# First 512 tokens of the output phase normalised during the last attention group, through a staging tile into a buffer that outlives the phase

## The chip, the cores and the metric

The kernel runs on one core of a Trainium2 chip. The metric is the device time of one execution in microseconds (us), lower is better. Engines: TensorE (PE, with PEld for its weight loads), VectorE (DVE), ScalarE (ACT), GpSimd (POOL) and SyncE (SP), which here only issues DMAs.

## What is computed

The reference, cut to what matters (x is 2 x 2048 x 1024, 32 query heads and 8 key heads of 32, causal):

```python
xn = _layernorm(x)
q, k, v = heads(xn @ Wq.T), heads(xn @ Wk.T), heads(xn @ Wv.T)
q, k = rope(q), rope(k)
scores = einsum('bhgtd,bhkd->bhgtk', q, k) / sqrt(32)
attn = softmax(where(causal, scores, min))
s = (attn @ v) @ Wo.T
g = silu(xn @ (qw * sw).T + bias)
out = x + s * g
```

## The kernel before, in words

The work goes through four stages, each a block of instructions in which the engines meet at the end. Preparation turns the weights into pairs of fp16 tiles (a high part and a rest). Phase A (phase_a) normalises x, multiplies by Wq, Wk, Wv and qw in 8 blocks of 512 tokens, and stores query and key pairs, values and the gate in device memory. Its VectorE steps at L491 to L499 rotate the queries, split them into high part (L498) and rest (L499); GpSimd adds the gate's bias at L431.

Phase B (phase_b) is the attention. It has 16 groups: 8 key heads times 2 sequences, group g being head g // 2 of sequence g % 2. A group has four query blocks (qb) of 512 tokens and 40 tiles of 128 keys by 4 heads. The order of TensorE's work within a group is written out by hand in TENSOR_ORDER, and group_schedule turns it into one list of items for all engines, from which each engine takes its own: "score" (TensorE L1107, then the exponential on ScalarE, L997), "max" (TensorE L1094, then VectorE's row maximum, L1033 or L1036), "values" (L1122), "sum" (L1143), "tile" (GpSimd: masks of the diagonal tiles, L943; adds of two tiles into one, L964; an adding DMA, L970), "evac" (ScalarE copies the values and the sums out of PSUM, L1006 and L1009), "store" (SyncE stores the raw context of a query block in device memory, L909, and gathers the row sums, L911), "invert" (VectorE's reciprocal of the sums, L1074), "inverse" (SyncE stores the reciprocals, L916) and "shift" (the maxima as extra rows of the queries, sent by SyncE at L900). The maxima run 118 items ahead of the scores, so the last group has 42 maxima left when its scores begin, and none after its 14th tile. Every engine works through its items in order and waits on semaphores with constant values; over_groups hands each group's items to the engines.

Phase C (phase_c) is the output phase: 8 blocks (nb) of 512 tokens. For each block and each head g, load_unit on SyncE loads a unit: the context (L1183, 256 KB) and the reciprocals spread over 32 partitions each (L1182, 256 KB). A unit's product is made by VectorE (scale_unit, L1212), its fp16 high part by ScalarE (high_unit, L1250), its rest by VectorE (rest_unit, L1216), all into the buffer cx, which has one half for even and one for odd blocks. TensorE (L1203) then computes 8 groups of 24 matmuls a block (4 token tiles t times 2 halves; 8 heads times three pairs of parts) in a ring of four PSUM banks. Only the first group of a block waits, head by head, for the rests. VectorE takes each group out of PSUM, times the gate (L1236), and adds x for each token tile (L1240); then it makes two units of the next block. ScalarE's queue stores the result of the tile (L1264) and loads the gate and x rows of the next block (L1254, L1255). load_unit of block nb waits for the rest of the same head in block nb - 1, as that frees the staging tiles craw and inv. For block 0 SyncE loads all eight units at the phase's start, and VectorE, ScalarE make them one after the other ahead of everything else.

## Time and profile before

| what | us |
| --- | --- |
| median of 3 runs (3050.61 to 3053.33) | 3050.87 |
| the profiled execution | 3052.13 |
| its span, from the first to the last instruction | 3050.3 |
| TensorE busy (94% of the span) | 2872.4 |
| VectorE busy (74%) | 2268.7 |
| ScalarE busy (57%) | 1725.5 |
| GpSimd busy (43%) | 1313.9 |

All rows come from the one profiled execution; times in them count from the start of its span. Phase B ends at about 2657 us, phase C is the rest. The mean granted clock of TensorE is 0.962 of full speed, where 1.00 is 2.4 GHz and 0.50 is 1.2 GHz.

### The profile page before, as it was taken

The page shows a single profiled execution, that of the slowest core. Times are in us where ns is not written, and L with a number is a line of the kernel's source. Part 1 is how long each engine was busy: PE and PEld are TensorE (multiplying, and loading weights), DVE is VectorE, ACT ScalarE, POOL GpSimd, SP SyncE. Part 2 cuts the span into 40 slices and gives each one's busy share as a digit, 9 for nine tenths or more (in the row PEclk, how much of TensorE's full clock was granted, in tenths as well). Part 3 has the DMA queues.
Part 4 walks back from the last instruction along what each step waited for, and adds up shares of the span by engine and source line. Part 5 has one row for each costly group of instructions (what it writes and reads, how often), then busy time and mean ns, then how long its engine had stood idle before and what let it go on. Part 6 is the DMA issues. An engine that isn't in the chain of part 4 may idle for free. (4 is left out here: it accounts for less than half of the span.)

```text
span 3050.3 us, 84056 instructions
## 1 busy us (share of the span) xinstructions
PE 2872.4 (94%) x34400; PEld 1344.1 (44%) x34400; DVE 2268.7 (74%) x5407; ACT 1725.5 (57%) x3092; POOL 1313.9 (43%) x1211
## 2 busy tenths in 40 slices
PE   4699999999969999999999999999999999669999
PEld 4355555555423444444444444444444444224444
DVE  7677777777459988988888888888888987034443
ACT  3232323222214898889889888987988898611110
POOL 1011111111103686677668667766866776600000
PEclk7799999999967999999999999999999999879999
DMA  6231322322250534443453444345344433567773
GB/s 248 80 105 53 98 85 83 100 77 66 63 149 6 115 79 94 102 93 70 98 125 72 95 98 93 70 98 122 73 98 98 93 71 71 131 200 242 243 240 137
DMA packets 187399, 330.62 MB, mean 108 GB/s; under 512 B 71936, under 2 KB 116992, under 8 KB 174464
## 3 DMA queue, kind: packets, MB, share of 16 engines
q1 hardware_dynamic: 159360, 174.11, 19.1%
q0 software_dynamic: 13824, 100.67, 16.6%
q10 hardware_dynamic: 13824, 50.34, 4.8%
q8 instruction: 281, 4.60, 0.6%
q14 instruction: 110, 0.90, 0.1%
HBM read 143.13 MB, written 80.22 MB: 73 GB/s over the span
## 5 line engine op out<-in xcount | busy, mean ns | idle before, releaser
L997 ACT ACTIVATE prob<-p_sc,exp_scale 128x512 f32<-128x512 f32 (+3 forms) x2560 | 1391.5, 633 | 267.7 <-PE p_sc L1107 255.3
L1033 DVE TENSOR_REDUCE mpart<-p_max 128x1 f32<-128x512 f32 x1536 | 957.6, 682 | 106.3 <-PE p_max L1094 101.8
L1094 PE MATMUL p_max<-ks,qs 96*32 96x512 f16 (+3 forms) x10240 | 858.7, 358 | 35.6 <-DMA qs<-q_pairs 20.2
L1107 PE MATMUL p_sc<-qs,ks 98*32 98x512 f16 (+3 forms) x10240 | 846.9, 349 | 9.8 <-ACT prob L997 7.1
L1122 PE MATMUL p_val<-prob,vs 128*32 128x512 f32 (+3 forms) x5120 | 585.6, 530 | 4.8 <-POOL prob L943 3.6
L1036 DVE CUSTOM_DVE_ANT_0 p_max<-p_max,future 128x128 f32<-128x128 f32 (+3 forms) x1024 | 478.7, 514 | 95.5 <-PE p_max L1094 92.9
L964 POOL TENSOR_TENSOR total<-prob 128x512 f32<-128x512 f32 x384 | 478.9, 1282 | 132.6 <-ACT prob L997 128.0
L964 POOL TENSOR_TENSOR psum<-prob 128x512 f32<-128x512 f32 x384 | 492.8, 1423 | 41.5 <-DMA total<-psum 32.0
L1094 PEld LDWEIGHTS p_max<-ks,qs 96*32 96x32 f16 x10240 | 286.8, 96 | 493.0 <-DVE mpart L1033 236.6
L1107 PEld LDWEIGHTS p_sc<-qs,ks 98*32 98x32 f16 x10240 | 286.8, 95 | 408.6 <-ACT prob L997 261.5
L657 PE MATMUL acc<-xt,w_qkv 128*128 128x512 f16 x1920 | 429.1, 380 | 1.2 <-ACT xt L581 1.2
L431 POOL TENSOR_TENSOR z<-z,bias 128x512 f32<-128x512 f32 x64 | 97.7, 1531 | 693.9 <-ACT z L628 693.9
L1203 PE MATMUL out_acc<-w_out,cx 128*128 128x512 f16 x1536 | 341.8, 384 | 51.4 <-DVE cx L1216 50.8
L943 POOL TENSOR_SCALAR_AFFINE_SELECT prob<-prob 128x512 f32<-128x512 f32 x256 | 170.1, 711 | 367.7 <-ACT prob L997 367.7
L657 PEld LDWEIGHTS acc<-xt,w_qkv 128*128 128x128 f16 x1920 | 187.4, 98 | 222.3 <-issue 4.5
L1203 PEld LDWEIGHTS out_acc<-w_out,cx 128*128 128x128 f16 x1536 | 149.4, 99 | 243.6 <-DVE cx L1216 66.1
L663 PE MATMUL acc<-w_gate,xt 128*128 128x512 f16 x1024 | 230.2, 379 | 0.0
L1250 ACT ACTIVATE cx<-craw_in 128x512 f16<-128x512 f32 x64 | 37.2, 622 | 317.4 <-DVE craw_in L1212 262.3
L491 DVE TENSOR_TENSOR qcos<-qraw,cs 128x512 f32<-128x512 f32 x80 | 62.9, 786 | 183.8 <-ACT qraw L621 183.3
L1122 PEld LDWEIGHTS p_val<-prob,vs 128*32 128x32 f32 x5120 | 152.6, 110 | 72.5 <-issue 15.5
L1143 PE MATMUL p_sum<-prob,ones 128*32 128x512 f32 (+3 forms) x2048 | 175.6, 432 | 0.0
L621 ACT ACTIVATE qraw<-acc 128x512 f32<-128x512 f32 x80 | 47.5, 594 | 218.2 <-PE acc L657 218.2
(100 smaller groups left out, 1943.3 us busy)
## 6 DMA issues: line engine op xcount, KB each, us to landing
total<-psum POOLq DMA_DIRECT2D x96, 1024.0 KB, 7.7
qs<-q_pairs SPq DMA_DIRECT2D x192, 128.0 KB, 4.1
xin<-in_x SPq DMA_DIRECT2D x32, 512.0 KB, 4.0
q_pairs<-pair SPq DMA_DIRECT2D x64, 256.0 KB, 2.9
gate<-gout SPq DMA_DIRECT2D x64, 256.0 KB, 2.2
contexts<-craw SPq DMA_DIRECT2D x64, 256.0 KB, 2.2
gin<-gate ACTq DMA_DIRECT2D x32, 512.0 KB, 6.5
inv_in<-sum_inverses SPq DMA_DIRECT2D x64, 256.0 KB
```

Of the source, the lines that this page charges most:

```text
L657: last = nc.tensor.matmul(out, lhsT, rhs, start=(n == 0), stop=(n == len(order) - 1))
L663: return nc.tensor.matmul(out, xt[:, u, a, j, t * P:(t + 1) * P], wf[:, b, j, half * TB:(half + 1) * TB], start=ends.get("start", False), ...
L943: nc.gpsimd.affine_select(out=part, in_=part, compare_op=ALU.is_ge, fill=0.0, base=0, pattern=[[0, G], [1, P]], channel_multiplier=-1).the ...
L964: nc.gpsimd.tensor_tensor(out, prob[:, (step - 1) % P_GEN, h, :], prob[:, slot, h, :], ALU.add).then_inc(tile_added, 1)
L997: nc.scalar.activation(prob[:, step % P_GEN, h, o:TB], p_sc[n % S_BANKS][:, o:TB], ACT.Exp, scale=c["exp_scale"][:, 0:1]).then_inc(exp_don ...
L1033: nc.vector.reduce_max(into, bank[:, 0:TB], AX.X).then_inc(max_taken, 1)
L1036: nc.vector.tensor_tensor_reduce(out=bank[:, 0:width], in0=bank[:, 0:width], in1=future[:, TB - width:TB], scale=1.0, scalar=LOWEST, op0=A ...
L1094: ins = nc.tensor.matmul(p_max[n % M_BANKS][w:w + DH, 0:width], qs[u][0:KD, qb, h, t * P + w:t * P + w + DH], ks[u][0:KD, cb * TB:cb * TB ...
L1107: ins = nc.tensor.matmul(p_sc[n % S_BANKS][w:w + DH, o:TB], ks[u][0:KS, kt * P + w:kt * P + w + DH], qs[u][0:KS, qb, h, o:TB], start=True, ...
L1122: ins = nc.tensor.matmul(p_val[h * DH:(h + 1) * DH, o:TB], vs[u][:, kt, :], prob[:, step % P_GEN, h, o:TB], start=(kt == 0), stop=(kt == T ...
L1143: ins = nc.tensor.matmul(p_sum[h * DH:(h + 1) * DH, o:TB], c["ones"][:, :], src, start=(kt == 0), stop=(kt == TT * (qb + 1) - 1))
L1203: ins = nc.tensor.matmul(bank[:, :], cx[:, u, a, g, t * P:(t + 1) * P], wo[:, b, g, half * TB:(half + 1) * TB], start=(m == 0), stop=(m == ...
```

## The change

In the last attention group (group 15) the items "first_load" and "first_scale" are put into the list after certain tiles: load k after tile 4(k + 1), scale k after tile 4(k + 1) + 2, for the heads k = 0 to 7. SyncE loads the context and reciprocals of head k, tokens 0 to 511 of the first sequence, into two staging tiles of one unit (cfirst, ifirst), after it has waited for those stores and for the rest of unit k - 1. VectorE then makes the product, the fp16 high part and the rest into cx_first, which is allocated ahead of phase B and lives through phase C. In phase C block 0 has no unit loads and no unit steps; TensorE doesn't wait for rests in it, and the unit loads of block 1 have nothing to wait for. The counts of the semaphores are one block less.

```diff
@@ -835,6 +835,7 @@
         sraw = sb("sraw", [P, 2, TB], F32)
         sums_in = sb("sums_in", [P, 2, G * TB // P], F32)
         rsum = sb("rsum", [P, 2, G * TB // P], F32)
+        cfirst, ifirst = sb("cfirst", [P, TB], F32), sb("ifirst", [P, TB], F32)
         p_max = [ps(f"p_max{i}", [P, TB], F32) for i in range(M_BANKS)]
         p_sc = [ps(f"p_sc{i}", [P, TB], F32) for i in range(S_BANKS)]
         p_val = ps("p_val", [P, TB], F32)
@@ -852,6 +853,8 @@
         inverse_stored = [sem(f"inverse_stored{s}") for s in range(2)]
         merged = [sem(f"merged{s}") for s in range(2)]
         ctx_stored = [sem(f"ctx_stored{s}") for s in range(2)]
+        first_in, first_scaled = sem("first_in"), sem("first_scaled")
+        first_high, first_rest = sem("first_high"), sem("first_rest")
         block = stack.enter_context(nc.Block())
 
         sc_ring = Ring(S_BANKS, B * N_S)
@@ -865,7 +868,21 @@
         def over_groups(body):
 
             for g in range(-1, NGROUP + 1):
-                body([(g + off, *item) for off, *item in sched if 0 <= g + off < NGROUP])
+                items = [(g + off, *item) for off, *item in sched if 0 <= g + off < NGROUP]
+                body(with_first_block(items) if g == NGROUP - 1 else items)
+
+        def with_first_block(items):
+
+            out, tiles = [], 0
+            for item in items:
+                out.append(item)
+                if item[1] == "tile":
+                    tiles += 1
+                    if tiles % 4 == 0 and tiles <= 4 * HKV:
+                        out.append((item[0], "first_load", tiles // 4 - 1))
+                    if tiles % 4 == 2 and 4 < tiles <= 4 * HKV + 2:
+                        out.append((item[0], "first_scale", tiles // 4 - 1))
+            return out
 
         @block.sync
         def _(sp):
@@ -909,6 +926,15 @@
                         sp.dma_start(ctx_dram[g // B, :, col], craw[:, qb % 2, :]).then_inc(ctx_stored[qb % 2], 16)
                         wait(sp, inverted, g * NQB + qb - 1)
                         sp.dma_start(sums_in[:, qb % 2, :], sraw[0:P:DH, qb % 2, :]).then_inc(gathered[qb % 2], 16)
+                    if kind == "first_load":
+                        k = s[0]
+                        stores = 16 * (B * k * NQB // 2 + 1)
+                        wait(sp, ctx_stored[0], stores)
+                        wait(sp, inverse_stored[0], stores)
+                        wait(sp, first_rest, k)
+                        sp.dma_start(cfirst[:, :], ctx_dram[k, :, 0:TB]).then_inc(first_in, 16)
+                        sp.dma_start(ifirst[:, :], inv_dram[k, :, 0:TB].unsqueeze(1).broadcast_to([G, DH, TB])
+                                     ).then_inc(first_in, 16)
                     if kind == "inverse":
                         qb = s[0]
                         wait(sp, inverted, g * NQB + qb + 1)
@@ -1072,6 +1098,17 @@
                         wait(dve, gathered[qb % 2], 16 * (n // 2 + 1))
                         wait(dve, inverse_stored[qb % 2], 16 * (n // 2))
                         nc.vector.reciprocal(rsum[:, qb % 2, :], sums_in[:, qb % 2, :]).then_inc(inverted, 1)
+
+                    if kind == "first_scale":
+                        k = s[0]
+                        wait(dve, first_in, 32 * (k + 1))
+                        nc.vector.tensor_tensor(cfirst[:, :], cfirst[:, :], ifirst[:, :], ALU.mult
+                                                ).then_inc(first_scaled, 1)
+                        wait(dve, first_scaled, k + 1)
+                        nc.vector.tensor_copy(c["cx_first"][:, 0, k, :], cfirst[:, :]).then_inc(first_high, 1)
+                        wait(dve, first_high, k + 1)
+                        nc.vector.tensor_tensor(c["cx_first"][:, 1, k, :], cfirst[:, :], c["cx_first"][:, 0, k, :],
+                                                ALU.subtract).then_inc(first_rest, 1)
 
             over_groups(body)
 
@@ -1156,7 +1193,7 @@
         sem = lambda name: stack.enter_context(nc.semaphore(name))
         craw = sb("craw_in", [P, HKV, TB], F32)
         inv = sb("inv_in", [P, HKV, TB], F32)
-        cx = sb("cx", [P, 2, 2, HKV, TB], F16)
+        cx = [c["cx_first"], sb("cx_second", [P, 2, HKV, TB], F16)]
         xin = sb("x_again", [P, TT, E], F32)
         gin = sb("gin", [P, TT, E], F32)
         res = sb("res", [P, TT, E], F32)
@@ -1177,13 +1214,11 @@
         def _(sp):
             def load_unit(nb, g):
 
-                wait(sp, rest_done, (nb - 1) * HKV + g + 1)
+                wait(sp, rest_done, (nb - 2) * HKV + g + 1)
                 col = slice(nb * TB, (nb + 1) * TB)
                 sp.dma_start(inv[:, g, :], inv_dram[g, :, col].unsqueeze(1).broadcast_to([G, DH, TB])).then_inc(raw_in[g], 16)
                 sp.dma_start(craw[:, g, :], ctx_dram[g, :, col]).then_inc(raw_in[g], 16)
 
-            for g in range(HKV):
-                load_unit(0, g)
             for nb in range(1, NBLK):
                 for g in range(HKV):
                     load_unit(nb, g)
@@ -1199,8 +1234,8 @@
                     order = [(a, b, g) for g in range(HKV) for a, b in ((0, 0), (0, 1), (1, 0))]
                     for m, (a, b, g) in enumerate(order):
                         if n == 0 and (a, b) == (0, 0):
-                            pe.wait_ge(rest_done, nb * HKV + g + 1)
-                        ins = nc.tensor.matmul(bank[:, :], cx[:, u, a, g, t * P:(t + 1) * P],
+                            wait(pe, rest_done, (nb - 1) * HKV + g + 1)
+                        ins = nc.tensor.matmul(bank[:, :], cx[u][:, a, g, t * P:(t + 1) * P],
                                                wo[:, b, g, half * TB:(half + 1) * TB],
                                                start=(m == 0), stop=(m == len(order) - 1))
                     ins.then_inc(group_done, 1)
@@ -1208,12 +1243,12 @@
         @block.vector
         def _(dve):
             def scale_unit(nb, g):
-                dve.wait_ge(raw_in[g], 32 * (nb + 1))
+                dve.wait_ge(raw_in[g], 32 * nb)
                 nc.vector.tensor_tensor(craw[:, g, :], craw[:, g, :], inv[:, g, :], ALU.mult).then_inc(scaled, 1)
 
             def rest_unit(nb, g):
-                dve.wait_ge(high_done, nb * HKV + g + 1)
-                nc.vector.tensor_tensor(cx[:, nb % 2, 1, g, :], craw[:, g, :], cx[:, nb % 2, 0, g, :],
+                dve.wait_ge(high_done, (nb - 1) * HKV + g + 1)
+                nc.vector.tensor_tensor(cx[nb % 2][:, 1, g, :], craw[:, g, :], cx[nb % 2][:, 0, g, :],
                                         ALU.subtract).then_inc(rest_done, 1)
 
             def units(nb, first, last):
@@ -1224,7 +1259,6 @@
                 if last == HKV:
                     rest_unit(nb, HKV - 1)
 
-            units(0, 0, HKV)
             for nb in range(NBLK):
                 for t in range(TT):
                     dve.wait_ge(xg_in[t], 32 * (nb + 1))
@@ -1246,8 +1280,8 @@
             def high_unit(nb, g):
 
                 wait(act, group_done, (nb - 1) * PER)
-                act.wait_ge(scaled, nb * HKV + g + 1)
-                nc.scalar.activation(cx[:, nb % 2, 0, g, :], craw[:, g, :], ACT.Copy).then_inc(high_done, 1)
+                act.wait_ge(scaled, (nb - 1) * HKV + g + 1)
+                nc.scalar.activation(cx[nb % 2][:, 0, g, :], craw[:, g, :], ACT.Copy).then_inc(high_done, 1)
 
             def load_rows(nb, t):
                 rows = slice(nb * TB + t * P, nb * TB + (t + 1) * P)
@@ -1256,8 +1290,6 @@
 
             for t in range(TT):
                 load_rows(0, t)
-            for g in range(HKV):
-                high_unit(0, g)
             for nb in range(NBLK):
                 for t in range(TT):
                     act.wait_ge(res_done, nb * TT + t + 1)
@@ -1309,6 +1341,7 @@
             c["bias"] = esb("bias", [P, E], F32)
             phase_a(nc, c, x, bias, tables, q_dram, k_dram.rearrange("(a g) d s t -> a (g d) s t", a=KT), v_dram, g_dram)
         c["w_out"] = sb("w_out", [P, 2, KC, E], F16)
+        c["cx_first"] = sb("cx_first", [P, 2, HKV, TB], F16)
 
         nc.disable_value_cache = True
         phase_b(nc, c, q_dram, k_dram, v_dram, ctx_dram, inv_dram, wo_pairs)
```

## Rows read from the trace of the kernel before

The columns of the windows are: stretch, its length, then the busy us (and instructions) of PE, PEld, DVE, ACT and POOL, the granted clock, the DMA engines' share and GB/s. A releaser is what ended an engine's idle time.

**Rows 1.** The page, busy time of each engine
```profile
PE 2872.4 (94%) x34400; PEld 1344.1 (44%) x34400; DVE 2268.7 (74%) x5407; ACT 1725.5 (57%) x3092; POOL 1313.9 (43%) x1211
```

**Rows 2.** Chain that ended last: start us, us, engine, line
```profile
...
2702.96 40.59 PE out_acc L1203 x174
...
2748.66 37.74 PE out_acc L1203 x174
...
2791.62 37.74 PE out_acc L1203 x174
...
3007.34 37.74 PE out_acc L1203 x174
...
```

**Rows 3.** Timeline, 2651 to 2702: start, us, work, [idle before <-releaser]
```profile
...
2651.92 0.60 ACT L1009 ACTIVATE sraw<-p_sum 128x512 f32<-128x512 f32 x1 [2.42 <-PE p_sum L1143]
...
2657.55 0.39 ACTq L1254 DMA_DIRECT2D gin<-gate  x1
2657.55 0.55 SPq L1182 DMA_DIRECT2D inv_in<-sum_inverses  x1
...
2680.13 0.69 DVE L1212 TENSOR_TENSOR craw_in<-craw_in,inv_in 128x512 f32<-128x512 f32 x1 [9.25 <-DMA craw_in<-contexts]
...
2681.48 1.46 PE L1203 MATMUL out_acc<-w_out,cx 128*128 128x512 f16 x3 [29.62 <-DVE cx L1216]
...
2701.61 0.69 DVE L1212 TENSOR_TENSOR craw_in<-craw_in,inv_in 128x512 f32<-128x512 f32 x1 [2.18 <-DMA craw_in<-contexts]
...
```

**Rows 4.** Windows of 2 us: engines busy, granted clock, DMA share, GB/s
```profile
...
2654.00:2656.00 2.00, 0.00 (x0) 0.00 (x0) 0.25 (x1) 0.00 (x0) 0.00 (x0) 0.54 0.08 17
...
2708.00:2710.00 2.00, 2.00 (x9) 0.87 (x8) 0.00 (x0) 0.00 (x0) 0.00 (x0) 0.81 0.33 102
...
```

**Rows 5.** Timeline, SyncE's issues of context loads (units 4, 5, 58, 59)
```profile
...
2669.93 7.16 SPq L1183 DMA_DIRECT2D craw_in<-contexts  x1
...
2677.71 3.14 SPq L1183 DMA_DIRECT2D craw_in<-contexts  x1
...
2951.87 6.10 SPq L1183 DMA_DIRECT2D craw_in<-contexts  x1
...
2958.69 2.37 SPq L1183 DMA_DIRECT2D craw_in<-contexts  x1
...
```

**Rows 6.** Timeline, start of the last group; last, the page's DMA issues
```profile
...
2549.84 0.32 SPq L909 DMA_DIRECT2D contexts<-craw  x1
...
2563.69 1.29 DVE L1033 TENSOR_REDUCE mpart<-p_max 128x1 f32<-128x512 f32 x2 [0.45 <-PE p_max L1094]
...
2564.94 0.56 SPq L911 DMA_DIRECT2D sums_in<-sraw  x1
...
2579.59 2.66 SPq L900 DMA_DIRECT2D qs<-mrows  x4
...
contexts<-craw SPq DMA_DIRECT2D x64, 256.0 KB, 2.2
...
```

**Rows 7.** Phase A: VectorE's slices (page), its cast, GpSimd's add (min/median/max)
```profile
DVE  7677777777459988988888888888888987034443
...
L498 DVE CAST pair<-qraw 128x512 f16<-128x512 f32 x79 | 35.4, 448 | 4.2 <-DVE qraw L494 0.3
...
L431 POOL TENSOR_TENSOR z<-z,bias x64: 1266/1591/1740, 129.4 to 865.3; 128x512 f32<-128x512 f32 x64
...
```

**Rows 8.** Timeline, GpSimd at the attention's end, and who waits
```profile
...
2605.79 9.92 POOL L964 TENSOR_TENSOR total<-prob 128x512 f32<-128x512 f32 x8 [2.22 <-ACT prob L997]
...
2628.74 4.97 POOL L964 TENSOR_TENSOR psum<-prob 128x512 f32<-128x512 f32 x4 [0.80 <-ACT prob L997]
...
2641.85 1.93 PE L1122 MATMUL p_val<-prob,vs 128*32 128x512 f32 x8 [3.32 <-POOL prob L943]
...
```

**Rows 9.** Windows of the output phase, columns as in rows 4
```profile
...
2657.00:2675.00 18.00, 0.00 (x0) 0.00 (x0) 0.69 (x1) 0.63 (x1) 0.00 (x0) 0.50 0.91 278
...
2790.00:2833.00 43.00, 41.82 (x194) 18.60 (x193) 20.94 (x29) 4.60 (x8) 0.00 (x0) 1.00 0.71 244
...
```

## The prediction

> **What bounds the kernel now.** I read the page first, then the chain of waits, then the timeline around the last stage. The page gives TensorE 94% of the span, so a change must either take work from it or fill a hole in front of it [rows 1]. The chain shows the hole: the last 10% of the span is one line, L1203, in blocks 42.96 us apart (2748.66, then 2791.62, and so on to 3007.34), each an unbroken run of 174 matmuls in 37.74 us, 0.217 us each; the last ends at 3045.1 and 5.2 us of tail bring 3050.3. Ahead of the first regular block the chain does not hold TensorE at work: its 40.59 us piece begins only at 2702.96 [rows 2]. The timeline tells what happens there. The attention stage's last real work is the copy at 2651.92, the output stage issues its first DMA at 2657.55, the second context unit has landed at 2680.13, and TensorE starts at 2681.48 after 29.62 us of nothing, only to run three matmuls per landed unit until the eighth lands at 2701.61 [rows 3]. So between 2657.6 and 2702.96 TensorE does 21 matmuls. By the windows it also stands at 0.50 of its clock (1.2 GHz) there: the level fell at about 2655, and came back to 1.00 (2.4 GHz) at about 2708.8, 5.8 us after the unbroken run began at 2702.96 [rows 2, 4].
>
> **Part by part.** (1) Block 0 of the output stage no longer waits for anything but the stage's start. TensorE can begin at about 2657.7. Its 192 matmuls take 192 x 0.217 = 41.6 us, and since the level is 0.50 at 2657 [rows 4] I charge the same 5.8 us at half speed, a loss of 2.9 us. Block 0 ends at 2702.2. From a block's end to the point where its successor's long run starts is 42.96 - 37.74 = 5.2 us [rows 2], so that point moves from 2748.66 to 2707.4: 41.3 us earlier, if everything that block 1 needs keeps up. The gates need gate and input rows (8 DMAs of ScalarE's queue, issued from 2657.55 on as before [rows 3]); four PSUM banks let TensorE do four groups, to about 2681, before it needs the first of them, so I cost this wait at nothing. The cover is gone if those rows land after 2681.
>
> (2) The list of unit loads on SyncE. Before it has 64 units (2 DMAs each), after it 56, and it starts at the same 2657.55. But each unit is now needed one block earlier. The list's own pace is what I size. With nothing beside it a unit lands every (2701.61 - 2680.13)/6 = 3.58 us [rows 3]. Each quarter block starts a burst on ScalarE's queue (one 512 KB store, two 512 KB loads), which slows the list. How much: a unit lands between the end of the issue of the unit two behind it and that of the unit three behind it (unit 4's issue ends at 2677.09 and unit 5's at 2680.85; unit 2 landed at 2680.13, between them). By that rule unit 56 landed between 2957.97 and 2961.06, say 2960 [rows 5]. At 3.58 us it would have landed at 2701.6 + 48 x 3.58 = 2873.4; the 86.6 us more are those of the 23 bursts that came before it, 3.8 us each. A block of the list so costs 8 x 3.58 + 4 x 3.8 = 43.8 us, against 42.96 of a block on TensorE: the list is nearly the bound already, and in the timeline each of its issues follows the one before at once, never held by a buffer.
> After the change unit 56 is the last one, and 27 bursts are ahead of it, four more, as block 0's now run inside the list. It lands at 2960 + 4 x 3.8 = 2975.2. Then 2.1 us for scale, high part and rest, 171 matmuls left of the last block at 0.217 = 37.1, and the tail of 5.2: 3019.6. The same from the front: unit 8 lands at 2701.6 + 3 x 3.8 = 2713 rather than 2701.6, so block 1's run is released at about 2715 and not at 2707.4, and six cycles of 43.8 follow. The gain of (1) shrinks from 41.3 to 30.7 us.
>
> (3) What the attention stage gets in return. Eight times: two DMAs of 256 KB on SyncE, and on VectorE a product, a copy to fp16 and a difference. Nearest rows: 128x512 tensor_tensor 0.69 us [rows 3], cast 0.45 [rows 7]; 1.83 us a unit, 14.6 us in all. The order of the schedule puts scale 0 behind the 16th of the last 42 maxima and scale 1 behind the 33rd; the others come after the last maximum, when VectorE has nothing left but small reciprocals. Scale 0 falls at about 2563.7; its loads leave SyncE after the store at 2549.84 and need some 4 us (a store of that size lands in 2.2), so they are there. Scale 1 falls at about 2574; its loads leave after 2565.5. Behind scales 0 and 1 on VectorE stand maxima on which TensorE waits for banks, with idle pieces such as the 0.45 us ahead of 2563.69 as buffer, so they cost TensorE between nothing and 3.7 us; ScalarE is full there and TensorE runs ahead of it, so I take 1. Behind the SyncE wait for unit 1's rest stands the row transfer of the last query block (issued 2579.59), which the scores need only when they reach the last query block, at tile 24 of 40, some 20 us later: nothing. Behind later waits stand inverses and sums whose readers are far off; at some 5.3 us a unit (two issues, 3 to 4 us to land, 1.83 of VectorE) the last is through at about 2612, 40 us before the stage's end. The schedule's times are those of [rows 6].
> GpSimd is the partner that can lose. From 2605.8 it waits for ScalarE once more, 0.80 us, its masks are what TensorE waits for 3.32 us at 2641.85, and in the stretch of VectorE's idle time it has 2.2 + 0.8 = 3.0 us of slack [rows 8]. Phase A's row bounds the clash: GpSimd's add of the same shape takes 1.59 us beside VectorE's product work and 1.27 at its least [rows 7]. VectorE is busy some two thirds of the time in those slices, so GpSimd loses 0.32 us per 1.07 us of such work: 0.55 a unit, 3.3 for units 2 to 7, nearly all of it absorbed. The other end is that GpSimd loses every microsecond, 11 for these six, or 8 after slack. I stay with phase A's row, the nearest, and take 1, as part of the slack may come too late. Together the attention stage grows by 2 us, between 0 and 12.
> The Trainium skill, "SBUF — State Buffer", section "Who interferes with whom", speaks against this change: a VectorE instruction with two SBUF inputs, or a cast in a two-port mode, holds the port pair it shares with GpSimd for the whole instruction, and the other side fully blocks. By it the upper end of the last paragraph would hold, and the time would be some 7 us longer than by phase A's row.
>
> Sum: 3050.3 - 30.7 + 2 = 3021.6 of span. The profiled execution has 3052.13 around a span of 3050.3; the median of the runs shown is 3050.87, 1.3 below it, so I take 28.7 off the median: 3022.
>
> **The rivals.**
> A. TensorE paces the stage after all: the bursts cost the list less once there is no backlog, or VectorE's waits thin them out. For: the DMA engines stand at 0.71 of their time in a regular block, not at 1 [rows 9]. Against: the list was never gated and still took 43.8 us a block. Time: 3050.87 - 41.3 + 2 = 3011.6, or 3010 with nothing lost in the attention stage.
> B. The clash with GpSimd costs its upper end. The adds, and with them the last masks, end 8 us later instead of 1: 3022 + 7 = 3029. For: GpSimd is at work nearly all of the stretch. Against: phase A's milder ratio. The Trainium skill's rule in the same section is this rival, whole blocks for whole instructions.
> C. Slower than before. Place: VectorE's wait for first_in ahead of scale 0 and scale 1. VectorE works in order, so the maxima behind it, TensorE's scores and ScalarE's exponentials all stop until the loads land. Price: the lateness of the loads, one for one. From issue to use they have 12 us (scale 0) and 8 us (scale 1); the sign turns only when the two waits together exceed 29 us, or 41 in the case of A. The context stores, of the same size, land in 2.2 us [rows 6].
> D. The change does not start TensorE early: something else of block 0, such as the gate rows, lands late. Every microsecond after 2681 costs one; these 4.2 MB share the engines with the units, at 0.91 of their time until 2675 [rows 9], and have most of it, as the second unit takes until 2680. If the rows came only with the eighth unit, 20 us would go: 3042.
>
> **How the numbers follow.** Forecast 0.58, A 0.21, B 0.14, C 0.02, D 0.05. The range takes in A's lower end, 3010, and B with the bound of the burst's price (4.1 in place of 3.8 for four bursts, and unit 56 at 2961, add 2): 3031. A difference under 0.2% (6 us) can't be told from none by such a measurement. D's worst and small cases of C give "same" 0.02, C alone "slower" 0.02; the rest, 0.96, is faster.
>
> **What would show it.** In the changed kernel's timeline L1203 starts within 2 us of the stage's first DMA, at 0.50 of the clock, and the level rises some 6 us later. VectorE's product of a unit in phase C waits for DMA in many blocks, not in the first alone, and the blocks are 43.5 to 44 us apart with the first hand-over some 7 us longer. If blocks stand 43.0 apart and no product waits for a DMA after block 0, A holds. If the stage starts more than 5 us later than 2657.6 with GpSimd's adds above 1.3 us, B holds. I am wrong if the stage's start moves by over 12 us, or if block 0 itself has holes.

## The result, and the profile after

The changed kernel takes 3034.61 us (median of 5 runs, 3033.66 to 3037.28) against 3052.16 us of the kernel before in the same series: ratio 0.9944, 95% interval 0.9929 to 0.9958. It is faster, by 17.5 us, where 28.7 had been forecast, and the time lies above the range. The profiled execution has a span of 3032.8 us.

The page of the changed kernel, busy time of each engine (answers to [rows 1]):

```profile
PE 2870.3 (95%) x34400; PEld 1337.2 (44%) x34400; DVE 2296.3 (76%) x5415; ACT 1723.2 (57%) x3084; POOL 1320.9 (44%) x1211
```

VectorE has 27.6 us more to do, though the change only moved its work, but for eight casts taken over from ScalarE. GpSimd has 7.0 us more with the same instructions. Both are the first signs of a clash.

The chain of waits of the changed kernel (start, length, what; answers to [rows 2]):

```profile
...
2705.62 20.50 DMA craw_in<-contexts
2726.14 0.69 DVE craw_in L1247
2727.49 39.09 PE out_acc L1238 x174
...
2771.85 37.74 PE out_acc L1238 x174
...
2814.95 37.74 PE out_acc L1238 x174
...
2945.20 39.43 PE out_acc L1238 x174
2989.87 37.74 PE out_acc L1238 x174
...
```

Block 1's long run is released by a unit load and starts at 2727.49, not at the 2709 that a forecast with TensorE as the pace (2707.4 plus the 2 us of the attention stage) would have. From there to 2989.87 are six cycles of 43.73 us on the mean, but they are not alike: the first is 44.36 and the second 43.10, the last 44.67. The first and the last hold a run that took 39.09 and 39.43 us in place of 37.74, which is the clock and not the list.

The timeline of the changed kernel, single pieces of it in order of time (start, length, engine, line, work, in brackets the idle time and its releaser; answers to [rows 3, 6 and 8]):

```profile
...
2548.48 0.32 SPq L926 DMA_DIRECT2D contexts<-craw  x1
...
2560.28 0.97 DVE L1105 TENSOR_TENSOR cfirst<-cfirst,ifirst 128x512 f32<-128x512 f32 x1
2561.29 1.40 DVE L1108 CAST cx_first<-cfirst 128x512 f16<-128x512 f32 x1
2562.72 1.64 DVE L1110 TENSOR_TENSOR cx_first<-cfirst,cx_first 128x512 f16<-128x512 f32 x1
...
2583.68 2.69 SPq L917 DMA_DIRECT2D qs<-mrows  x4
...
2627.02 6.03 DVE L1105 TENSOR_TENSOR cfirst<-cfirst,ifirst 128x512 f32<-128x512 f32 x1 [5.53 <-DMA ifirst<-sum_inverses]
...
2649.05 1.94 PE L1159 MATMUL p_val<-prob,vs 128*32 128x512 f32 x8 [5.59 <-POOL prob L969]
...
2659.28 0.32 SPq L926 DMA_DIRECT2D contexts<-craw  x1
...
2664.25 0.53 SPq L1219 DMA_DIRECT2D inv_in<-sum_inverses  x1
2664.29 43.82 PE L1238 MATMUL out_acc<-w_out,cx_first 128*128 128x512 f16 x192 [5.70 <-PEq L819]
...
2679.11 0.35 ACTq L1296 DMA_DIRECT2D out<-res  x1
...
2692.11 0.35 ACTq L1296 DMA_DIRECT2D out<-res  x1
...
2708.49 0.35 ACTq L1296 DMA_DIRECT2D out<-res  x1
...
2715.33 0.35 ACTq L1296 DMA_DIRECT2D out<-res  x1
...
2726.14 0.69 DVE L1247 TENSOR_TENSOR craw_in<-craw_in,inv_in 128x512 f32<-128x512 f32 x1 [6.76 <-DMA craw_in<-contexts]
...
2899.45 0.69 DVE L1247 TENSOR_TENSOR craw_in<-craw_in,inv_in 128x512 f32<-128x512 f32 x1 [0.70 <-DMA craw_in<-contexts]
...
2943.85 0.69 DVE L1247 TENSOR_TENSOR craw_in<-craw_in,inv_in 128x512 f32<-128x512 f32 x1 [1.87 <-DMA craw_in<-contexts]
...
```

Between 2726.14 and 2899.45 no product of a unit waits for a DMA; from 2899 to 2944 five do, 0.2 to 1.9 us each.

Three lengths sum the result up, and each experiment below is read by them. The **attention stretch**, from the store of group 14's last block to that of group 15's: 2659.28 - 2548.48 = 110.8 us; before it was 2652.54 - 2549.84 = 102.7. The **release**, from the output stage's first DMA to block 1's long run: 2727.49 - 2664.25 = 63.2 us. And the **output stage**, from its first DMA to the end: 368.5 us, before 392.7. So 24.2 us are won in the output stage and 8.1 lost in the attention, and the last group began 1.4 us earlier in this execution: 24.2 - 8.1 + 1.4 = 17.5. TensorE starts 0.04 us after the stage's first DMA, and its block 0 is one unbroken run of 43.82 us.

Windows of the output stage's start in the changed kernel (columns as in [rows 4]):

```profile
...
2664.00:2682.00 18.00, 17.71 (x72) 7.59 (x73) 3.33 (x4) 0.63 (x1) 0.00 (x0) 0.87 0.94 285
2682.00:2708.00 26.00, 26.00 (x122) 11.77 (x121) 8.52 (x12) 1.89 (x3) 0.00 (x0) 1.00 0.65 210
2708.00:2728.00 20.00, 5.77 (x21) 1.76 (x20) 8.56 (x13) 2.52 (x4) 0.00 (x0) 0.63 0.74 253
...
```

The hole that stood ahead of block 0 now stands in part behind it: from 2708 to 2728 TensorE works 5.77 us, and its clock falls from 1.00 to a mean of 0.63 of full speed (it is 2.4 GHz at 1.00), so that the next 174 matmuls take 39.09 us and not 37.74.

### The profile page after: what moved, and what is told of

Its sections match the earlier page's. It is cut to its first block and busy times, and to the rows that moved or that the text cites. A ratio compares the mean times of both kernels' runs of the same rounds, so it can differ in the third digit from the quotient of the medians.

```text
span 3032.8 us, 84064 instructions
## 1 busy us (share of the span) xinstructions
PE 2870.3 (95%) x34400; PEld 1337.2 (44%) x34400; DVE 2296.3 (76%) x5415; ACT 1723.2 (57%) x3084; POOL 1320.9 (44%) x1211
## 5 line engine op out<-in xcount | busy, mean ns | idle before, releaser
L1059 DVE TENSOR_REDUCE mpart<-p_max 128x1 f32<-128x512 f32 x1536 | 957.6, 682 | 107.1 <-PE p_max L1131 102.3
L431 POOL TENSOR_TENSOR z<-z,bias 128x512 f32<-128x512 f32 x64 | 97.7, 1530 | 694.9 <-ACT z L628 694.9
L1238 PE MATMUL out_acc<-w_out,cx_second 128*128 128x512 f16 x768 | 170.4, 383 | 18.0 <-DVE cx_second L1251 17.8
L1238 PE MATMUL out_acc<-w_out,cx_first 128*128 128x512 f16 x768 | 171.4, 385 | 10.4 <-PEq L819 5.7
L1270 DVE SCALAR_TENSOR_TENSOR res<-out_acc,out_scale,gin 128x512 f32<-128x512 f32 x64 | 47.7, 750 | 155.8 <-PE out_acc L1238 143.2
```

Source lines behind the costliest of these rows:

```text
L1059: nc.vector.reduce_max(into, bank[:, 0:TB], AX.X).then_inc(max_taken, 1)
L1238: ins = nc.tensor.matmul(bank[:, :], cx[u][:, a, g, t * P:(t + 1) * P], wo[:, b, g, half * TB:(half + 1) * TB], start=(m == 0), stop=(m == ...
```

## The experiments

Theory after the result: the attention stage pays about 8 us for the units, and the output stage is paced by the list of unit loads (the second half of this holds for the first release alone, as the profiles below show). What was to be settled: which part of the unit work costs the 8 us, and whether the list is bound by its queue, by the DMA engines, or by what runs beside it.

**The two halves apart.** b_only has the attention stage of the changed kernel and the output stage of the one before. c_only has the converse, with one instruction more:

```diff
+            pool.memset(c["cx_first"][:, :, :, :], 0.0).then_inc(future_done, 1)
```

> The changed attention stage alone, with the output stage as before (block 0's units are made twice, those of the attention stage are not read). Theory: the attention stage pays about 8 us for the eight units, 5.4 of them before the last row maximum, where VectorE's unit steps stand ahead of maxima, and 2.7 at its end, where GpSimd is the last. So the output stage starts at about 2665 in place of 2657.6 and the whole takes 7 to 8 us more than the kernel before (about 3059). Rival: the stage's shift in the one trace is chance or comes from the output stage's code; then this kernel takes the time of the kernel before within 2 us.

Measured: 3060.49 us, ratio to the kernel before 1.0024 (1.0014 to 1.0035), 7.9 us more. Its attention stretch is 110.9 us. In its timeline:

```profile
2662.25 0.32 SPq L926 DMA_DIRECT2D contexts<-craw  x1
...
2667.18 0.53 SPq L1219 DMA_DIRECT2D inv_in<-sum_inverses  x1
```

> The changed output stage alone: block 0's buffer is set to zero by GpSimd at the start of the attention stage and its eight units are left out, so 512 rows of the output lack the attention part. Theory: the output stage starts at 2657.6 as before and lasts the same 368.6 us as in the changed kernel (release of block 1's long run 63 us after the start, then six cycles of 43.7), so the time is 24 us below the kernel before. Rival: the attention stage's unit work disturbs the output stage, which then lasts nearer to the 362 us of my forecast here: 30 us below.

Measured: 3024.82 us, ratio 0.9907 (0.9892 to 0.9922), 27.8 less than the kernel before by the medians, 25.4 by the profiled spans (3024.9 against 3050.3). The stretch is 102.3 us, the release 61.5, the output stage 367.4. The halves add up: -27.8 + 7.9 = -19.9 beside the measured -17.5. The loss belongs to the attention stage, the missing 6 us of gain to the output stage alone.

**Units behind the last maximum.** late moves them; the reciprocals of odd units go into the tile future, which is free by then:

```diff
-                    if tiles % 4 == 0 and tiles <= 4 * HKV:
-                        out.append((item[0], "first_load", tiles // 4 - 1))
-                    if tiles % 4 == 2 and 4 < tiles <= 4 * HKV + 2:
-                        out.append((item[0], "first_scale", tiles // 4 - 1))
+                    if tiles in (10, 14):
+                        out.append((item[0], "first_load", tiles // 14))
+                    if tiles >= 14 and (tiles - 14) % 3 == 0 and (tiles - 14) // 3 < HKV:
+                        out.append((item[0], "first_scale", (tiles - 14) // 3))
+                    if tiles >= 15 and (tiles - 15) % 3 == 0 and (tiles - 15) // 3 < HKV - 2:
+                        out.append((item[0], "first_load", (tiles - 15) // 3 + 2))
```

> All eight unit steps of VectorE behind the last row maximum (from tile 14 of 40 on, one each three tiles), with two staging tiles so that loads and steps overlap. Theory: what cost 5.4 us was VectorE's unit work ahead of maxima; without it the output stage starts 4 to 6 us earlier than in the changed kernel, at 2658 to 2660, and the time is about 5 us below it. Rival: the cost is the clash with GpSimd's adds or the loads' traffic wherever the steps stand; then the start stays at 2664 within 1.5 us.

Measured: 3033.68 us, ratio 0.9938 (0.9924 to 0.9951); the interval takes in the changed kernel's 0.9944. My theory fell, the rival held. What stood ahead of maxima is indeed gone (from the first store to the row transfer 29.77 us, as the 29.75 before; 35.2 in the changed kernel), but the stretch is 110.0 us: the same loss comes further on. The timeline of late:

```profile
...
2579.43 11.49 POOL L992 TENSOR_TENSOR total<-prob 128x512 f32<-128x512 f32 x8 [2.59 <-ACT prob L1025]
2590.88 6.25 POOL L992 TENSOR_TENSOR psum<-prob 128x512 f32<-128x512 f32 x4
...
2628.87 5.88 DVE L1111 CAST cx_first<-cfirst 128x512 f16<-128x512 f32 x1
...
```

Eight adds of GpSimd take 11.49 us where eight took 9.92 [rows 8], and one cast of VectorE takes 5.88 us, as long as GpSimd's four adds in a row beside it. Both engines hold each other up.

**One clash instead of three, and none.** All three start from late, whose `raw` is the whole staging tile. late_psum writes the product into an idle bank of PSUM; late_narrow lets VectorE's instructions cover 16 columns; narrow_noload also shrinks both loads of a unit to 16 x 16 elements (the first is shown). The three edits, cut, the first two against late, the third against late_narrow:

```diff
-                        raw = cfirst[:, k % 2, :]
+                        raw = p_max[k % M_BANKS][:, :]
```

```diff
-                        raw = cfirst[:, k % 2, :]
+                        raw = cfirst[:, k % 2, 0:16]
```

```diff
-                        sp.dma_start(cfirst[:, k % 2, :], ctx_dram[k, :, 0:TB]).then_inc(first_in[k % 2], 16)
+                        sp.dma_start(cfirst[0:16, k % 2, 0:16], ctx_dram[k, 0:16, 0:16]).then_inc(first_in[k % 2], 16)
```

> The late arrangement (units behind the last maximum), with the product written into a bank of p_max in PSUM, which has no user any more: of VectorE's three instructions of a unit only the product still has two SBUF inputs, and the copy to fp16 reads PSUM. Late took 109.97 us from the store of group 14's last block to the last store, against 102.70 before; GpSimd's adds took 1.41 and 1.53 us there against 1.24. Theory: the 7.3 us are GpSimd's adds held up by VectorE's SBUF accesses. Then with one clash in place of three the stretch falls to 104 to 106 us and the adds to about 1.3 us. Rival: the loads' traffic or the queues cost the 7 us; then the stretch stays at 109 to 111.

> The late arrangement with all loads and all steps, but VectorE's three instructions of a unit cover 16 of 512 columns (the rest of block 0's buffer is zero, so 512 rows of the output lack most of the attention part). Theory: without VectorE's long accesses the stretch falls to within 1 us of the 102.7 of the kernel before. Rival: loads, semaphores and SyncE's waits cost; the stretch stays above 106.

> As late_narrow, but each load brings only 16 x 16 elements, so the order of waits is the same and the traffic is gone (512 rows of the output lack most of the attention part). late_narrow's stretch was 105.34 us against 102.70 before, and TensorE waited 2.3 us for the adding DMA in it. Theory: the loads' traffic makes the adding DMA late; without it that wait is 0 and the stretch is 102.3 to 103. Rival: SyncE's waits in the attention stage cost; the stretch stays above 104.5.

Measured, with GpSimd's 48 adds of the last group in all (before: 60.5 us):

| kernel | stretch, us | 48 adds, us | what it still has |
| --- | --- | --- | --- |
| late | 110.0 | 66.7 | all |
| late_psum | 107.0 | 63.2 | loads, one product with two SBUF inputs |
| late_narrow | 105.3 | 60.6 | loads, 16 columns |
| narrow_noload | 102.73 | 60.5 | waits and issues only |
| the kernel before | 102.70 | 60.5 | |

(medians of the first three: 3033.68, 3032.41 and 3031.57 us; the differences in time are at the edge of what runs can tell, so I read the stretches, each from a single profile.) late_psum came to 107, just outside the 104 to 106 I had expected, and late_narrow to 105.3, where I had expected 103.7 at most: the theory with GpSimd's adds as the only price is too small. In late_narrow the adds are back at 60.6 us and 2.6 us of the stretch still remain. The groups of GpSimd and VectorE in late_psum, attention's last group:

```profile
L992 POOL TENSOR_TENSOR psum<-prob 128x512 f32<-128x512 f32 x24 | 32.0, 1473 | 1.8 <-DMA total<-psum 1.8
L992 POOL TENSOR_TENSOR total<-prob 128x512 f32<-128x512 f32 x24 | 31.2, 1334 | 9.2 <-ACT prob L1025 9.2
...
L1111 DVE CAST cx_first<-p_max 128x512 f16<-128x512 f32 x8 | 5.5, 692 | 0.3
L1113 DVE TENSOR_TENSOR cx_first<-p_max,cx_first 128x512 f16<-128x512 f32 x8 | 5.5, 691 | 0.3
```

The same cast took 2184 ns on the mean in late and 1530 in the changed kernel; from PSUM it takes 692 every time, and the difference 691 instead of 1409. This agrees with the Trainium skill, "SBUF — State Buffer", section "Who interferes with whom", by which VectorE contends with GpSimd's reads when it has two inputs in SBUF, or works in a two-port mode as a cast can, and does not with at most one SBUF input outside those modes. In late_psum the cast and the difference, with none and one, are back at 0.69 us, while the product, the one step left with two, still takes 1957 ns on the mean in four units and 996 in the other four. The rest of the price is a second mechanism. In the timeline of late_narrow:

```profile
...
2605.60 1.06 PE L1186 MATMUL p_sum<-total,ones 128*32 128x512 f32 x8 [2.26 <-DMA total<-psum]
2606.93 5.32 ACT L1026 ACTIVATE prob<-p_sc,exp_scale 128x512 f32<-128x512 f32 x9 [2.30 <-PE p_sc L1150]
2607.69 9.92 POOL L993 TENSOR_TENSOR total<-prob 128x512 f32<-128x512 f32 x8 [4.64 <-ACT prob L1026]
...
```

TensorE waits 2.26 us for GpSimd's adding DMA (issued at 2593.60, while four SyncE loads went out at 2592.2 to 2595.6), ScalarE starves for 2.30 and GpSimd waits on it. The same sum in narrow_noload does not wait at all, and the one after it, which waits 0.34 us in late_narrow, waits 0.25:

```profile
...
2603.70 1.03 PE L1185 MATMUL p_sum<-total,ones 128*32 128x512 f32 x8
...
2609.33 1.06 PE L1185 MATMUL p_sum<-total,ones 128*32 128x512 f32 x8 [0.25 <-DMA total<-psum]
...
```

Counted from the store of group 14's last block, that sum starts 56.3 us in with the loads and 53.8 without: 2.5 of the 2.6 us between the two stretches are there. So these profiles share out late's 7.3 us as 2.6 for the loads' traffic and 4.6 for VectorE's accesses, with the added waits and issues on SyncE free. Each is one profile, and the next paragraph shows how far one can be off: that both parts exist is shown, by the adds and by the wait; their sizes are estimates. Whether VectorE's accesses also make the adding DMA itself late was not separated: in late, TensorE waits 3.5 us for it in two waits.

**Does it vary?** Two more profiles: the changed kernel again, and poolq (below) again, which has the same attention stage.

> The changed kernel once more, one look, to see how much its attention stretch varies (110.8 us in its first profile, 117.8 with the same attention stage in the kernel with GpSimd's queue). Theory: what varies is how late the adding DMA and the unit loads are to each other, so the stretch is 109 to 118 and long where TensorE's sum waits for that DMA or GpSimd for ScalarE; the output stage lasts 368 to 369 us in any case. Rival: the stage is fixed at 110.8 and the 117.8 came from the other kernel's code.

> The kernel with the reciprocal loads on GpSimd's queue once more, one look. Theory: the attention stretch is again somewhere in 109 to 118, and the output stage has its release 56 us after its start and cycles of 43.0 as in the first look. Rival: the stretch is again 117 to 118, so that something in this kernel lengthens it.

Measured: attention stretches of 110.8 and 115.8 us in the changed kernel, 110.9 in b_only, 117.8 and 109.7 in poolq, 111.1 in rows1_late (below): the stage varies by 8 us without any difference in its instructions, where the kernel before has 102.7 and c_only 102.3, one profile each. Output stages of the changed kernel: 368.5 and 367.7 us. In the timeline of the 115.8 us stretch:

```profile
2638.73 5.44 POOL L990 TENSOR_TENSOR psum<-prob 128x512 f32<-128x512 f32 x4 [2.43 <-DMA total<-psum]
...
2647.76 4.91 POOL L990 TENSOR_TENSOR psum<-prob 128x512 f32<-128x512 f32 x4 [2.41 <-DMA total<-psum]
2654.65 1.93 PE L1159 MATMUL p_val<-prob,vs 128*32 128x512 f32 x8 [9.24 <-POOL prob L969]
```

GpSimd twice waits 2.4 us for its own adding DMA to free a tile, and TensorE then 9.24 us for its mask, 3.32 before [rows 8]. The long stretches are not more of the clash: GpSimd's adds take 65.3 to 65.6 us in the profiles of 110.8, 115.8 and 117.8 us alike, and VectorE's 24 unit instructions 38.8 us in the first but 28.7 and 28.6 in the two long ones. That every long stretch comes from a late adding DMA was not tried on its own.

**The list of unit loads.** poolq moves half of the list to GpSimd's queue, idle in this stage:

```diff
-                sp.dma_start(inv[:, g, :], inv_dram[g, :, col].unsqueeze(1).broadcast_to([G, DH, TB])).then_inc(raw_in[g], 16)
...
+        @block.gpsimd
+        def _(pool):
+            for nb in range(1, NBLK):
+                for g in range(HKV):
+                    wait(pool, rest_done, (nb - 2) * HKV + g + 1)
+                    col = slice(nb * TB, (nb + 1) * TB)
+                    pool.dma_start(inv[:, g, :], inv_dram[g, :, col].unsqueeze(1).broadcast_to([G, DH, TB])
+                                   ).then_inc(inv_loaded[g], 16)
```

> The changed kernel with the reciprocal loads of the output stage on GpSimd's queue in place of SyncE's. Theory: the list of units is bound by one queue, not by the DMA engines (0.72 busy), so two queues side by side land the units sooner: the release of block 1's long run comes 48 to 52 us after the stage's start in place of 63, the cycles fall from 43.7 to 43.0, and the time is 14 to 18 us below the changed kernel. Rival: the DMA engines or memory are the bound; then the release stays at 60 us or later and the time within 3 us of the changed kernel.

Measured: 3027.0 us, ratio 0.9917 (0.9903 to 0.993), 7.6 us under the changed kernel by the medians, where I had expected 14 to 18. The release is 56.3 us (55.5 in the second profile) in place of 63.2, where I had expected 48 to 52; the cycles are 43.0, and the output stage 357.7 us (second profile) in place of 368. The chain of poolq_again:

```profile
...
2720.62 39.07 PE out_acc L1247 x174
...
2764.94 37.74 PE out_acc L1247 x174
...
2979.87 37.74 PE out_acc L1247 x174
...
```

From 2764.94 on the cycles are (2979.87 - 2764.94)/5 = 42.99 us: TensorE's pace. The same five cycles, without the first that holds the slow clock, are (2989.87 - 2771.85)/5 = 43.60 us in the changed kernel's first profile. But in its second profile they are (2995.03 - 2779.36)/5 = 43.13, and no product waits for a DMA after the release (43.11 over six cycles in the kernel before). The chain of after_again:

```profile
...
2733.61 40.48 PE out_acc L1238 x174
2779.36 37.74 PE out_acc L1238 x174
...
2995.03 37.74 PE out_acc L1238 x174
...
```

So behind the first release one queue just about keeps up with TensorE: it cost the changed kernel some 3 us in one profile, 1.7 of them by the clock that fell after a wait, and less than 1 in the other. What the second queue takes away is mainly in the first release, 7.7 us of it. And there the DMA engines become the limit: while one queue left them 0.65 busy in the 26 us of block 0's later part, two queues fill them, in the windows of poolq_again:

```profile
2683.00:2709.00 26.00, 26.00 (x123) 11.77 (x121) 10.90 (x16) 2.52 (x4) 2.66 (x4) 1.00 1.05 296
2709.00:2721.00 12.00, 3.94 (x17) 1.41 (x16) 6.14 (x10) 1.89 (x3) 1.47 (x3) 0.81 1.05 266
```

Theory and rival thus both have a part: the queue was the bound at 63 us, and the full DMA engines are the likely reason why the release did not come at 48 to 52; rows0_later below, which starts fewer bytes with the stage, speaks for it.

rows1_late keeps block 1's gate and x rows out of block 0:

```diff
-                    if nb + 1 < NBLK:
+                    if 0 < nb and nb + 1 < NBLK:
                         load_rows(nb + 1, t)
...
+                if nb == 0:
+                    for t in range(TT):
+                        load_rows(1, t)
```

> The changed kernel, in the output stage block 1's gate and x rows are loaded only after block 0's last result is stored, not tile by tile inside block 0. Theory: the hand-over to block 1 is late because those loads run inside the list of units: unit 8 landed 61.9 us after the stage's start against 44.1 in the kernel before, 17.8 more for four bursts. Without their loads (two thirds of each burst) the release of block 1's long run comes 50 to 54 us after the stage's start in place of 63. The time gains less, 0 to 6 us, as the same bytes then press on block 1's units. Rival: the list is slow for another reason (TensorE's reads, the first 4.2 MB of rows); the release stays at 61 or more.

Measured: 3035.83 us, ratio 0.9947 (0.9934 to 0.996), no gain. The release is at 2716.75 - 2666.84 = 49.9 us, as expected, 13 us sooner. It is all given back in the next block, whose release is at 2773.68, 57 us later and 106.8 us after the stage's start (107.6 in the changed kernel), and the output stage lasts 367.8 us. In its timeline:

```profile
...
2716.75 39.49 PE L1238 MATMUL out_acc<-w_out,cx_second 128*128 128x512 f16 x174 [2.64 <-DVE cx_second L1251]
...
2725.80 1.41 DVE L1270 SCALAR_TENSOR_TENSOR res<-out_acc,out_scale,gin 128x512 f32<-128x512 f32 x2 [8.33 <-DMA x_again<-in_x]
...
```

Six products of block 2 wait for unit loads on the way, one of them 8.69 us. The bursts do make the list late, as the step of the forecast had it; on one queue they were moved, not saved.

**Together.** late_psum_poolq joins late_psum and poolq. rows0_later adds a change in the order of the rows, two tiles first, the rest as tiles are done:

```diff
-            for t in range(TT):
+            for t in range(2):
                 load_rows(0, t)
...
+                    if nb == 0 and t < 2:
+                        load_rows(0, t + 2)
+                    elif nb + 1 < NBLK:
+                        if nb == 0:
+                            load_rows(1, t - 2)
                         load_rows(nb + 1, t)
```

> Late units with the product in PSUM, and the output stage's reciprocal loads on GpSimd's queue. Theory: both costs fall together; the attention stretch is 104 to 106 us, the release comes 56 us after the stage's start as with that queue alone, cycles are 43.0: 3020 to 3023 us. Rival: the attention stage keeps its 110 us or more; then about 3027 as with that queue alone.

Measured: 3022.88 us, ratio 0.9901 (0.9887 to 0.9915). The time is as expected, though the stretch, 108.3 us, is above the 104 to 106 (TensorE waits 2.4 us for the adding DMA in it); the release is 56.35 us.

> The best kernel so far (late units, product in PSUM, reciprocals on GpSimd's queue), with the gate and x rows of block 0's third and fourth token tile loaded when its first and second are done, and block 1's shifted behind them. Theory: the 4.2 MB of rows that start with the output stage hold up the first units; with half of them out of the way the release of block 1's long run comes 51 to 53 us after the stage's start in place of 56.35, and the time is 2 to 4 us under that kernel. Rival: the bytes only move to a later place in the same block and the release stays at 56 us.

Measured: 3015.15 us, ratio 0.9879 (0.9862 to 0.9895), 7.7 us under that kernel (6.7 by the ratios, as the two come from different series), more than expected, 19 under the changed kernel and 36.5 under the one before (3051.61 in its series). The release is 50.3 us in place of 56.35, and the first cycle too is one of 43.0, in its chain:

```profile
...
2714.70 37.74 PE out_acc L1250 x174
...
2757.66 37.74 PE out_acc L1250 x174
...
```

Here every long run lasts 37.74 us, where the first took 39.80 in that kernel: nowhere in the stage does TensorE's clock fall again, once it has risen in block 0. So the output stage is 351.2 us in place of 359.3, 6.0 us by the release and 2.1 by the clock. This version beats the changed kernel and the one before. How it would do with the attention stage of the changed kernel was not tried.

## Why the prediction missed, step by step

The hole ahead of block 0, and that it closes: right. TensorE starts with the stage, and block 0 takes 43.82 us against 41.6 + 2.9 = 44.5. The 192 matmuls with a low clock at first were sized well.

The gate rows in time: right for TensorE, which never stopped in block 0.

The list of unit loads as the new pace: this step failed, in two places. The first is the size of the first release: "unit 8 lands at 2701.6 + 3 x 3.8", 55.5 us after the stage's start, and it landed after 61.9. The bursts ahead of it were four and not three (2679, 2692, 2708 and 2715, all before 2726), since TensorE's block 0 does not wait for the list and so all its bursts come first; and each cost (61.9 - 44.1)/4 = 4.45 us, not 3.8. The sum by four bursts would have given 59.3, still 2.6 short. This cost 5.7 us: the release came 63.2 us after the start, forecast 57.5.

The second is "six cycles of 43.8 follow", with the list as their pace. The mean came out at 43.73, but that is luck: of the 262.4 us of all six, 1.35 and 1.69 are two runs at a fallen clock, for which the forecast had no term, and six cycles of TensorE's own 42.99 make 257.9, which leaves some 1.4 us for the list. Only five products waited for a DMA behind the release in the first profile, and none in the second, whose five later cycles are 43.13. That is rival A's sign behind the first release; its time did not come, as A had the release early too. The forecast's own rows held a hint: (2960 - 2701.6)/6 = 43.07 us for eight units, which is the cycle of TensorE in the kernel before. It turned this into 43.8 by counting four bursts in each block where six blocks had held 23, and rows of a list that runs just as fast as TensorE cannot tell which of the two sets the pace.

The price in the attention stage, "I stay with phase A's row, the nearest, and take 1, as part of the slack may come too late. Together the attention stage grows by 2 us": this step failed in size, 8.1 us, within the bounds that I gave it (0 to 12) but far from the value taken. What GpSimd's adds lose was sized well: 65.3 - 60.5 = 4.8 us for eight units, 0.60 a unit beside the 0.55 from phase A, and far from the 1.83 of the upper end. Three other things were wrong. That loss was taken as "nearly all of it absorbed", in a stretch in which the adds stand back to back, and it was not. VectorE's share was counted at 1.83 us a unit, and the eight units took 38.8 us, 4.85 each, as VectorE too is held up; scale 0 stood 4.0 us ahead of maxima and scale 1 2.1, and the row transfer came 5.4 us late (late shows that the total is the same without this delay). And the traffic of the loads was costed only as a landing time, never as a delay of the adding DMA for which TensorE and GpSimd wait; it has some 2.6 of 7.3 us in late. How the 8.1 divide in the changed kernel itself stays open. Rival B, "The clash with GpSimd costs its upper end", came nearest, with a start of the stage 6.7 us later and adds of 1.36 us, above its 1.3; but its 8 us met the 8.1 by luck, as its mechanism, GpSimd losing every microsecond of VectorE's work, gave 4.8. With B's price and the forecast's output stage the time would have been 3029.

The chain of loads in the attention stage was given 5.3 us a unit and an end at 2612; it took 10 to 16 us a unit, and the last unit ended at 2650, 9 us before the stage's last store. It held nothing up there by itself, but the last product ran beside GpSimd's last adds.

Rival C (VectorE waits for the loads ahead of maxima) did not occur: no product ahead of the last maximum waited for a DMA. D did not occur.

The range ended at 3031, with B's price and 2 us for the bursts. Both errors went the same way, 6.1 us in the attention stage and 6.5 in the output stage, 1.4 less by the earlier start of the last group: 11.2 us of span. The range had joined B with only a small error of the other step.

## What to carry to other kernels

When work is moved under another engine's work, cost its effect on both engines of a shared port: look at how densely the partner works in that very stretch, and whether the partner's last instruction is what the stage ends with. Operands in PSUM are a cheap way out. When a stage's first wait is removed, ask what list of transfers runs behind it, and count every transfer that the earlier start now puts ahead of the item that is needed. When a list runs as fast as the engine beside it, its rows do not tell which of the two is the pace; only a change of one of them does. A new order of loads may only shift a wait within a queue; a second queue, and loading first what is needed first, took 17 us here.

## What the hardware showed that I had not expected

VectorE waits for GpSimd as much as the reverse: a product of 0.69 us took 6.03 beside back-to-back adds, a cast 0.45 us in phase A and 5.88 here. A cast of 16 columns still took 736 ns on the mean in late_narrow. While one queue carried the unit loads, they were late by block 0's end although the DMA engines were 0.65 busy in its later part; the same loads on two queues filled the engines (1.05 in the view, 296 GB/s against 210) and the release came 7 to 8 us sooner. And with plain loads of 512 KB on SyncE's queue a sum on TensorE waited 2.26 us for an adding DMA of GpSimd's queue that it did not wait for without them. The same attention stage took from 109.7 to 117.8 us in six profiles, with GpSimd's adds between 64.9 and 65.6 us in all of them.
